# Two heads per quadrant in the first attention's projections, stage-one weights by pairs of heads, and a last batch with fewer rows added on GpSimd

**Profiler page.** How to read it: one execution, slowest core, us unless ns; L and a number is a source line. 1 busy time by engine, 2 the same in 40 slices (tenths; PEclk the granted TensorE clock), 3 DMA queues, 4 the chain that set the end, 5 groups by cost and what they waited for, 6 DMA issues and landing times.

```text
span 1027.7 us, 15558 instructions
## 1 busy us (share of the span) xinstructions
PE 888.6 (86%) x5880; PEld 666.7 (65%) x5880; DVE 586.8 (57%) x1102; ACT 397.3 (39%) x801; POOL 477.5 (46%) x478
## 2 busy tenths in 40 slices
PE   4996777788899877999988989989889889899974
PEld 3584666656798755777766767667667667665532
DVE  3214555242223655666758857857866865964645
ACT  2322222221122213545455455355355355345442
POOL 3002222127000502787677676666666566456760
PEclk9956878789899978999999999999999899999996
DMA  9207000226985100000000000000001000000000
GB/s 206 83 1 245 2 1 1 58 84 216 323 292 204 33 17 15 1 10 24 1 24 10 1 17 21 1 9 29 1 9 29 1 9 13 1 10 6 8 12 9
DMA packets 42150, 52.27 MB, mean 51 GB/s; under 512 B 12214, under 2 KB 35688, under 8 KB 41820
## 3 DMA queue, kind: packets, MB, share of 16 engines
q1 hardware_dynamic: 41052, 49.63, 15.6%
q0 software_dynamic: 1024, 1.64, 0.5%
HBM read 45.80 MB, written 5.36 MB: 50 GB/s over the span
## 4 chain that ended last, share of the span: by engine, by line
PE 65%; DVE 15%; DMA 6%; ACT 5%; issue 5%; POOL 2%; SPq 0%; POOLq 0%; ACTq 0%; DVEq 0%
PE ps L1125 12%; PE ps L1137 9%; PE ps L1105 6%; PE ps L1049 5%; PE ps L973 4%; PE ps L1160 3%; PE ps L1076 3%; DVE nm L1827 2%; PE ps L1054 2%; PE ps L986 2%; DMA xs<-xs_scratch 2%; PE ps L784 2%; PE ps L811 2%; PE ps L862 2%; PE ps L847 1%
## 5 line engine op out<-in xcount | busy, mean ns | idle before, releaser
L569 POOL TENSOR_TENSOR acc<-acc,pt 120x800 f32<-120x800 f32 (+1 forms) x160 | 306.9, 1918 | 126.0 <-ACT pt L1556 93.2
L1556 ACT ACTIVATE pt<-ps 120x400 f32<-120x400 f32 (+1 forms) x384 | 189.5, 504 | 237.3 <-PE ps L1125 230.0
L1827 DVE TENSOR_REDUCE nm<-ps 128x1 f32<-128x482 f32 (+1 forms) x336 | 215.9, 655 | 109.6 <-PE ps L1105 107.2
L1125 PE MATMUL ps<-qh,khl 128*120 128x400 f32 (+1 forms) x384 | 167.9, 437 | 24.9 <-ACT pt L1556 24.6
L1105 PE MATMUL ps<-khl,qh 128*128 128x482 f32 (+1 forms) x336 | 136.5, 409 | 11.7 <-DVE nm L1827 10.0
L1137 PE MATMUL ps<-pt,kv 120*64 120x400 f32 (+1 forms) x768 | 141.4, 503 | 0.0
L1125 PE MATMUL ps<-ql,kh 65*120 65x400 f32 (+1 forms) x384 | 137.2, 357 | 0.0
L1125 PEld LDWEIGHTS ps<-qh,khl 128*120 128x120 f32 (+1 forms) x384 | 73.4, 191 | 72.1 <-ACT pt L1556 36.1
L1137 PEld LDWEIGHTS ps<-pt,kv 120*64 120x64 f32 (+1 forms) x768 | 51.2, 136 | 64.5 <-issue 56.4
L1049 PEld LDWEIGHTS ps<-x3T,wqb 128*128 128x128 f32 x512 | 77.3, 197 | 6.9 <-DVE xyz L1798 1.7
L1049 PE MATMUL ps<-x3T,wqb 128*128 128x100 f32 x512 | 75.7, 276 | 2.7 <-ACT x3T L1330 1.4
(11 more groups left out here) (270 smaller groups left out, 1367.7 us busy)
## 6 DMA issues: line engine op xcount, KB each, us to landing
egu<-_L_ffn_gate_up_proj_dram SPq DMA_DIRECT2D x14, 1024.0 KB, 6.2
edn<-in_L_ffn_down_proj_dram SPq DMA_DIRECT2D x14, 512.0 KB, 7.5
spread<-inv_scratch SPq DMA_DIRECT2D x30, 100.0 KB, 2.7
craw<-in_ctx_dram SPq DMA_DIRECT2D x8, 360.0 KB
wo_n<-in_L_xattn_Wo_dram SPq DMA_DIRECT2D x1, 2048.0 KB, 10.9
wq_n<-in_L_xattn_Wq_dram SPq DMA_DIRECT2D x1, 2048.0 KB, 9.7
xs_scratch<-zero SPq DMA_DIRECT2D x1, 1792.0 KB, 12.7
xs<-xs_scratch SPq DMA_DIRECT2D x14, 128.0 KB, 5.6
```

Source lines behind the costliest of these rows:

```text
L569: nc.gpsimd.tensor_tensor(total[r, :, :], before[r, :, :], pt[j % PT_BUF][r, :, :], ALU.add).then_inc(p_added, 1)
L1125: last = mm(ps[0:key_rows(t), k % 2, 0:HT], lhs[:, keys], rhs[:, HT * a:HT * a + HT], start=first, stop=not first)
L1556: nc.scalar.activation(pt[j % PT_BUF][0:rows, k % 2, :], ps[0:rows, k % 2, 0:HT], ACT.Exp).then_inc(p_ready, 1)
L1827: nc.vector.tensor_reduce(nm3[0:w, i, n:n + 1], ps[0:w, 3 + m % 2, 0:MN], AX.X, ALU.max).then_inc(m_reduced, 1)
```

**Timings so far.**

| what | value |
|---|---|
| median of 3 runs | 1025.56 us (1021.11 to 1026.66) |
| the profiled execution: time, span | 1029.42 us, 1027.7 us |
| TensorE matmul busy | 888.6 us (86%) |
| VectorE busy | 586.8 us (57%) |
| ScalarE busy | 397.3 us (39%) |
| GpSimd busy | 477.5 us (46%) |
| chain that ended last | TensorE 65%, VectorE 15%, DMA 6%, ScalarE 5%, issue 5%, GpSimd 2% |

**Computes.**

```python
x = x + L0_xattn(layernorm(x), ctx)     # 16 heads of 16; causal, so only context rows 0..99 count
x = x + L0_ffn(layernorm(x))            # 8 experts, top-1 routing, plus a shared expert
x = x + L1_xattn(layernorm(x), ctx)     # 16 heads; scores over all 1444 rows; latent keys of 64
x = x + L1_ffn(layernorm(x))            # ternary weights, 8-bit activations, RMS norm inside

# L0_xattn
qh, kh, vh = heads(q @ Wq.T), heads(k_latent @ Wk.T), heads(k_latent @ Wv.T)
attn = softmax(where(causal, qh @ kh.T / 4, min))
out  = (attn @ vh) @ Wout.T

# L1_xattn: products of weights that the kernel makes ahead of the tokens
# amat[h] from W_qr[h] (192 x 64) and W_kr[h] (64 x 64)
# bmat[h] = Wo[:, h] @ w_kc_kv[h],   wqb[h] = Wq[h].T @ w_kc_q[h]
```

**Patch.**

- Queries and keys of the first attention are projected with two heads of 16 in each quadrant of 32, so keys take two groups instead of four. VectorE writes each query group twice, each time multiplied by a 0/1 column (`parity`) that blanks one head of the pair. Products over a quadrant then see one head.
- The amat steps take four heads each instead of two, with the second head of each pair in partitions 64 to 127; there are 4 of them, with two result banks each.
- Scores, mask and maximum of batch 0 come ahead of the weight stage. Its exponential is done two heads at a time on ScalarE in the bmat steps.
- The exponential takes the maximum as its bias, head by head (16 instructions a batch); the subtraction on GpSimd goes.
- The value product has the probabilities as the stationary operand and 17 moving columns a head; the result needs no transpose back.
- In the last unit of the second attention GpSimd adds the first 9 of 12 tiles; TensorE sums the rest. The feed-forward of batch 6 is placed at earlier slots of batch 7.

```diff
-LAST_GU_SLOT, LAST_SILU_SLOT, LAST_HIDDEN_SLOT = (31, 37, 39), 32, (38, 40)
+LAST_GU_SLOT, LAST_SILU_SLOT, LAST_HIDDEN_SLOT = (31, 32, 33), 32, (33, 34)
+LAST_UP_BANK = 3
...
-LAST_SQ_SLOT, LAST_HN_SLOT, LAST_H_NORM_SLOT = 40, 42, 42
-LAST_QH_SLOT = (44, 45, 46, 47)
+LAST_SQ_SLOT, LAST_HN_SLOT, LAST_H_NORM_SLOT = 35, 36, 36
+LAST_QH_SLOT = (38, 40, 42, 43)
+LAST_HQ_SLOT, LAST_KEEP_HQ_SLOT, LAST_DOWN_SLOT = 45, 46, 47
+ADDED_LAST = KT - 3
...
         def add_weights(pool, j):
 
             u, t = j // KT, j % KT
+            if u == NU - 1 and t >= ADDED_LAST:
+                return
             pool.wait_ge(p_ready, 2 * j + 2)
             if t == 0:
                 return
...
-                if i < B:
-
-                    pool.wait_ge(s0_max, i + 1)
-                    nc.gpsimd.tensor_tensor(sm[i % 2][:, :, :], sm[i % 2][:, :, :],
-                                            mx0[i % 2][:, :].unsqueeze(2).to_broadcast([S, NH, S]),
-                                            ALU.subtract).then_inc(s0_shifted, 1)
-                if i >= 2:
-                    b = i - 2
-                    pool.wait_ge(var2_ready, b + 1)
-                    power(rstd[:, b:b + 1], veps[:, b:b + 1], S).then_inc(rstd2_ready, 1)
+            for b in range(B):
+                pool.wait_ge(var2_ready, b + 1)
+                power(rstd[:, b:b + 1], veps[:, b:b + 1], S).then_inc(rstd2_ready, 1)
 
             pool.wait_ge(xs_cleared, 16)
...
+                    o = proj_bank()
+                    mm(o[:, 0:HT], wkT[:, 128 * g:128 * g + 128], ctx0T[:, HT * n:HT * n + HT], start=True, stop=True).then_inc(proj_done, 1)
+                    job += 1
                     o = proj_bank()
                     for c in range(DC):
-                        last = mm(o[:, 0:HT], wqT[:, c, g, :], xnT[:, c, HT * n:HT * n + HT], start=c == 0, stop=c == DC - 1)
+                        last = mm(o[:, 0:HT], wqT[:, c, 128 * g:128 * g + 128], xnT[:, c, HT * n:HT * n + HT],
+                                  start=c == 0, stop=c == DC - 1)
                     last.then_inc(proj_done, 1)
-                    job += 1
-                    o = proj_bank()
-                    mm(o[:, 0:HT], wkT[:, g, :], ctx0T[:, HT * n:HT * n + HT], start=True, stop=True).then_inc(proj_done, 1)
                     job += 1
             for b in range(B):
                 o = proj_bank()
...
+            def scores0(b):
+
+                tok = slice(S * b, S * b + S)
+                for g in range(NG):
+                    for i in range(HG):
+                        p = slice(HS * i, HS * i + HS)
+                        last = mm(ps[0:S, i, S * g:S * g + S], qT[p, g, tok], kT[p, g // 2, tok], start=True, stop=True)
+                last.then_inc(s0_done, 1)
+
+            pe.wait_ge(proj_kept_a, 8)
+            pe.wait_ge(proj_kept_v, 8)
+            scores0(0)
+            pe.wait_ge(ld_st1, 48)
             pe.wait_ge(w_kept, 10)
-            for j in range(2):
-                for i in range(8):
...
+                last = turn(ps[:, 4, CD * j:CD * j + CD], wkr_n[:, 2 * j:2 * j + 2, :].rearrange("d h r -> d (h r)"), ident[0:CD, 0:CD])
+            last.then_inc(st_turned, 1)
 
             def stage_turn(i):
-                pe.wait_ge(st_kept, i + 1 if i < 2 else i - 1 + 2)
-                o = ps[:, 4 + i % 2, :]
...
-                    for j in range(4):
-                        last = turn(o[0:RD, 96 * j:96 * j + 96], wqr_n[:, 4 * i + j, :], ident[0:96, 0:96])
+                pe.wait_ge(st_kept, i)
+                o = ps[:, 4 + (i + 1) % 2, :]
+                if i < ST_A:
+                    for j in range(2):
+                        h = 4 * i + 2 * j
+                        for k in range(2):
...
+                pe.wait_ge(st_kept, i + 2)
                 if i >= 2:
                     pe.wait_ge(st_product_kept, i - 1)
...
+                if i < ST_A:
+                    if i == 1:
+                        pe.wait_ge(s0_masked, 1)
+                    for j in range(2):
+                        for k in range(3):
+                            for e in range(2):
+                                r = slice(RD * e, RD * e + RD)
+                                last = mm(ps[:, ST_BANK[i % 2] + e, (3 * j + k) * CD:(3 * j + k + 1) * CD], lxyz[i % 2][r, j, k, :],
+                                          wkrT[r, 2 * i + j, :], start=True, stop=True)
+                else:
+                    o = ps[:, 6 + i % 2, :]
...
@@ -812,56 +835,36 @@
                               start=True, stop=True)
                 last.then_inc(qb_product, 1)
 
-            pe.wait_ge(vaug_set, 2)
-            pe.wait_ge(proj_kept_a, 12)
-            pe.wait_ge(proj_kept_v, 12)
+            pe.wait_ge(vaug_set, 1)
             pe.wait_ge(st_product_kept, ST1)
             for step in range(B + 3):
-                if step < B:
+                if 1 <= step < B:
 
                     b = step
...
                         last.then_inc(p0_turned, 1)
-                    if b:
-                        pe.wait_ge(vT_kept, b)
-
-                    if b >= 3:
-                        logits(b - 3)
                     pe.wait_ge(s0_masked, min(step + 1, B))
...
-                    pe.wait_ge(p0_kept_v, b + 1)
-                    for i in range(HG):
-                        for g in range(NG):
-                            h = HG * g + i
-                            last = mm(ps[HS * i:HS * i + HS, 6, S * g:S * g + S], vaug[:, b, h, :],
-                                      pT[:, NG * i + g, :], start=True, stop=True)
-                    last.then_inc(pv0_done, 1)
+                    pe.wait_ge(p0_kept, 2 * b + 2)
...
+
+                    b = step - 1
+                    if b >= 3:
+                        logits(b - 3)
+                    for h in range(NH):
+                        last = mm(ps[0:S, 6, (HD + 1) * h:(HD + 1) * h + HD + 1], pT[:, l0_place(h), :], vaug[:, b, h, 0:HD + 1],
+                                  start=True, stop=True)
+                    last.then_inc(pv0_done, 1)
                 if 2 <= step <= B + 1:
...
-
-                    b = step - 1
-                    pe.wait_ge(vT_kept, b + 1)
-                    for g in range(NG):
-                        last = turn(ps[0:S, 4, 128 * g:128 * g + 128], vT[:, S * g:S * g + S], ident[:, :])
-                    last.then_inc(v_turned, 1)
 
...
+                    if b == B - 1 and s == LAST_HQ_SLOT:
+                        turn_hq(B - 2)
+                    if b == B - 1 and s == LAST_DOWN_SLOT:
+                        ffn_down(B - 2)
...
 
-            sum_weights(NU - 1)
-            for part in range(2):
+            def last_sums():
+
+                pe.wait_ge(p_added, (KT - 1) * (NU - 1) + ADDED_LAST - 1)
+                parts = [(key_rows(0), acc[(NU - 1) % 2])]
+                for t in range(ADDED_LAST, KT):
+                    parts.append((key_rows(t), pt[(KT * (NU - 1) + t) % PT_BUF]))
+                for n, (rows, src) in enumerate(parts):
+                    for a in range(2):
+                        last = mm(ps[CD * a:CD * a + CD, 0, 0:HT], ones[0:rows, :], src[0:rows, a, :],
+                                  start=n == 0, stop=n == len(parts) - 1)
+                last.then_inc(sums_done, 1)
+
+            last_sums()
+            for part in range(4):
                 attention_out(B - 1, part)
-            turn_hq(B - 2)
-            for part in range(2, 4):
-                attention_out(B - 1, part)
...
+            def exponent0(b, h0=0, n=NH):
+
+                act.wait_ge(s0_max, b + 1)
+                for h in range(h0, h0 + n):
+                    last = nc.scalar.activation(sm[b % 2][:, h, :], sm[b % 2][:, h, :], ACT.Exp, scale=HD ** -0.5,
+                                                bias=mx0[b % 2][:, h:h + 1])
+                if h == NH - 1:
+                    last.then_inc(s0_exp, 1)
+
...
+                if i >= ST_A:
+                    exponent0(0, 2 * (i - ST_A), 2)
 
             for step in range(B + 3):
                 if 1 <= step <= B:
                     b = step - 1
-                    act.wait_ge(p0_turned, 2 * b + 1)
...
                 o = ps[:, job % 4, :]
-                if job < 16:
-                    last = nc.vector.tensor_copy(kT[:, job // 2 % NG, HT * (job // 8):HT * (job // 8 + 1)], o[:, 0:HT])
+                if job < 8:
+                    for v in range(2):
+                        last = ts(qT[:, 2 * (job // 2 % 2) + v, HT * (job // 4):HT * (job // 4 + 1)], o[:, 0:HT],
+                                  parity[:, v:v + 1], None, ALU.mult)
                 else:
...
+            def mask0(b):
+
+                dve.wait_ge(s0_done, b + 1)
+                if b >= 2:
+                    dve.wait_ge(p0_turned, 2 * (b - 1))
+                m = sm[b % 2]
+                tt(m[:, :, :].rearrange("p (i g) k -> p i g k", i=HG),
+                   ps[0:S, 0:HG, 0:HT].rearrange("p i (g k) -> p i g k", g=NG),
```

(139 more changed lines are left out.)

80 lines of the change are left out of this document (26 added, 54 removed).

**Predicted.** TensorE was taken to bound the kernel where the change acts, except a load at the loop's start and GpSimd's final additions. Gains of 10 + 8 + 0 + 9 + 3 = 30 us gave 995 us, likeliest 994, range 982 to 1005.

**Outcome.** New time over old: 0.9708, so faster.

| kernel | runs | median | range | ratio to before (95% interval) |
|---|---|---|---|---|
| before | 4 | 1026.11 us | 1021.11 to 1028.88 | |
| changed | 4 | 1000.39 us | 988.59 to 1011.18 | 0.9708 [0.9656, 0.976] |
| changed, a second series beside the experiments | 6 | 998.81 us | 985.10 to 1007.06 | 0.9653 [0.9578, 0.9728] |

The kernel is about 3% faster. Its own executions lie further apart than those of before: 985 to 1011 us in ten runs. Medians and ranges take in all executions; the ratios and their intervals leave out those more than 1.5% above the fastest of their kernel, and the second profile of the changed kernel (1007.06 us) and that of the kernel with the halves one after the other (1013.15 us) are of such executions.

A forecast was written before the change was run, and what follows sets the result against it.

The forecast's parts named there:

- Projections: Query and key projections: four of eight equal rounds remain, VectorE's two masked copies fit behind a round; 10 us less.
- Weight stage: Amat steps: four at 4.4 us replace eight at 3.4, 9.5 us less; batch 0's scores and mask return 1.5; 8 less.
- First scores: Batch 0's scores moved ahead of the weight stage: no gain, since TensorE afterwards waits for the same kcq_n load.
- Loop over batches: First attention's seven loop steps: 13 us each instead of 14.3, despite a value product of about 5 us; 9 us less.
- End: Kernel's end: no 3.3 us GpSimd wait, about 2 more for multiplying, batch 6's feed-forward leaves (1.5); 3 us less.

**Why the sum was right and two of its terms were not.**

The prediction was 994 us, 982 to 1005, with 0.95 for faster. Measured were 1000.39 us, and 998.81 in the second series. The parts below are read from one profile of each kernel.

**The main cause of the gain** is TensorE work removed ahead of the first attention's loop, in the projections and the weight stage. The load issue that ends them came at 60.6 us instead of 82.5, 22 of the 27.5 us by which the span shrank. Two runs show it in their traces. With the 24 query and key matmuls computed twice their rounds took 21.0 us instead of 11.7 and the loads were issued 8.5 us later; the kernel took 1008.1 us, against 999 to 1000 as changed. With the pairs of amat products in sequence instead of by turns the weight stage took 32.0 us instead of 25.1; the kernel took 1009.2, which is not clear of the scatter. The second run accounts for about half of the weight stage's gain; that the rest comes from fewer and wider transposes is argued from the traces.

**Projections, 10 us expected, about 8 measured.** Four of eight rounds went. The stage took 11.7 us, where half of 20.0 would be 10.0. The eight rounds of before were not equal, as the prediction had them: the first took 3.1 us (19.73 to 22.87), the others 2.4 each. Of the four that remain the first took 4.5 us (18.58 to 23.09), for a cause left open, the others 2.4. The masked copies on VectorE hid behind TensorE, as expected.

**Weight stage, 8 us expected (9.5 less 1.5), 14.35 measured.** This term was too small. A step of four heads was put at 4.4 us; the products took 2.8, the same as half of them had before, so a whole step took 3.8 (from the products' start at 43.35 us to the next at 47.15). Of the scores and mask of the first batch, for which 1.5 us were set aside, the mask and maximum ran on VectorE beside the first products and delayed nothing; the scores took 0.9 us of TensorE ahead of the stage, and are not in the 14.35. With the two 64-partition halves in sequence the same 24 matmul instructions took 4.59 us, by turns 2.83, both at the lower clock. The Trainium skill, page "TensorE: Matmul & The Clock Gate", section "Part 3: Packing small matmuls — row/col tiling", says that a weight load overlaps matmuls in flight only when their row groups differ. These two times agree with it.

**First scores, nothing expected, nothing measured.** The load of kcq_n lands 14 us after the stage's end with or without them. With the first softmax put back in the loop the kernel took 999.15 us. The head start turned into 9.7 us of TensorE waiting for that load. In that run's profile the loop was shorter (103.0 us, against 109.1 to 114.7 in four profiles with the head start and the same value product) and what follows longer (819.3 us, against 812.6), so the kernel's equal time is a sum of parts that scatter.

**Loop over batches, 9 us expected, 3.1 measured: the step that failed.** The price of the value product had been seen (32 loads of 100x100, 5 us at the lower clock; it took 5.35), but its effect on the clock had not. The loop's clock was 0.79, and the prediction had no term for a fall of it. It fell to 0.62, and to 0.60 in a second profile. In five of six steps VectorE and GpSimd were off the chain of waits, where before they had stood between the output product and the next transposes, so that TensorE's work and each loss of clock lengthened the step. With the value product alone turned back to its old direction and order, five steps ran at full clock in 9.8 us each, the stretch from the first wqb product to the shared expert took 90.3 us instead of 112.5, and the kernel took 977.5 us, 21 less. The rest of the loop's change was thus worth about 25 us (115.6 to 90.3), and the new value product gave 22 back; against the four profiles with the changed loop (109.1 to 114.7 us) it is 19 to 24.

How much of these 22 us is the clock can be estimated from steps of the changed kernel: 10.8 us at 0.82, 16.65 at the lower level, 13.7 on average. Against 9.8 with the old product at full clock, about 1 us a step is in the instructions, and the remaining 3 us are mostly the clock's. No run held the clock and changed the product, so this split is an estimate.

With the old value product the clock was full while TensorE was recorded busy for 83% of five steps; in two steps of the changed kernel it was half of that with TensorE recorded busy for 94%. The Trainium skill, page "TensorE: Matmul & The Clock Gate" again, section "Part 1: The HAM clock gate (the "warmup" mystery)", has the clock halved by default and released by activity. The two stretches do not fit that if recorded busy time is taken for activity. The measurement decides: the recorded busy time didn't tell the clock here. What in the value product lowers the clock, its 17 moving columns or its 100x100 loads, no run here tells apart.

**End, 3 us expected, about 2 measured.** From the start of the last 16 value matmuls to the end of the span it is 31.9 to 32.0 us in seven profiles that have the new end, and 34.0 before. Everything behind the first attention gained 2.4 us in the profiled pair, but that stretch took 811.8 to 819.5 us in the seven and 815.05 before, so only the 2 us are clear. No run took the end apart. In the trace the last sum's wait for GpSimd of 3.3 us is gone, four matmul instructions became 16, and the last value products ran at the lower clock (4.65 us instead of 2.91).

The errors of the weight stage and of the loop had opposite signs, 6 us each in the profiled pair. That the total was met nevertheless is luck.

**What to carry to other kernels.**

- When a change takes other engines off the chain, TensorE's own time and clock become the step's length. Then price each TensorE instruction group of the step, old and new, at both clock levels (here 10.8 us a step at 0.82 and 16.65 at the lower level), and ask whether the clock of before can still be assumed.
- Turning a product round to save a transpose trades a 32-column weight load with 100 moving columns for a 100-column load with 17. Here the trade cost about 21 us of the kernel's time (998.8 against 977.5), while the transposes and the copy that it saved took 0.6 us each a batch, at full clock.
- Before work is moved ahead of a stage, look at what the next stage waits for. Here a load started at the stage's end took 14 us, longer than the moved work, and the move changed the kernel's time by nothing that could be measured.

**What the runs showed of the hardware.**

- TensorE recorded as 94% busy ran at granted clock 0.50 for 33 us; recorded as 83% busy, in a loop that differs only in the value product and what serves it, it ran at 1.00 for 49 us. What sets the two apart for the clock is not shown.
- Pairs of products in the two 64-partition halves of the array, by turns, took 2.83 us for 24 matmul instructions (1.2 GHz), in sequence 4.59. In the value product with the values stationary, the 32 matmul instructions of 16 heads, each writing 32 result partitions, took 0.89 us when consecutive heads wrote different groups of partitions and 1.99 us when four heads in a row wrote the same one, both at full clock.
